# Filling products moved from the head into the conditioning chain, and the bias-row copy moved from ScalarE to VectorE

### Which function is being tuned?

```python
def _L0_cond_ref(x, embedding, W0, b0, W1, b1, W2, b2, weight, bias_k):
    h = jax.nn.gelu(embedding @ W0 + b0, approximate=False)
    h = jax.nn.gelu(h @ W1 + b1, approximate=False)
    att = jax.nn.softmax((h @ W2 + b2) / T, axis=-1)
    agg_w = jnp.einsum('bk,koi->boi', att, weight[..., 0])
    agg_b = att @ bias_k
    out = jnp.einsum('boi,bih->boh', agg_w, x) + agg_b[:, :, None]
    return out

x = x + _L0_ffn_ref(_L0_cond_ref(x, cond_128, ...), ...)
x = x + _L1_ffn_ref(_L1_cond_ref(x, cond_128, ...), ...)
```

### What does the change do?

At the head `keep_busy` issues seven products instead of nine. One more is issued in each of the two waits for the GELUs, and one more in the wait behind the bias-row product. The copy of `arow` out of PSUM goes from ScalarE's queue to VectorE's, behind the mixing matrix and ahead of the copy of `attb`. On TensorE the first chunk of tile 0's mixing (`mix(0, 0)`) now stands ahead of the product that spreads the bias rows. In step 0 the four mixing chunks of tile 1 now stand ahead of `base_part(0, 1, True)`, the product with `Wlo` of weight block 1.

```diff
@@ ScalarE
-            act.wait_ge(mm_cond, 8)
-            nc.scalar.copy(arow, arow_bank).then_inc(arow_copied, 1)
             act.wait_ge(consts, 3)
             split_w(0, 0)
             split_y_quarter(0)
@@ VectorE
             last.then_inc(m_ready, 1)
+            dve.wait_ge(mm_cond, 8)
+            nc.vector.tensor_copy(arow, arow_bank).then_inc(arow_copied, 1)
             dve.wait_ge(mm_cond, 7)
             nc.vector.tensor_copy(attb[:, :, :].rearrange("p s k -> p (s k)"), atts_bank).then_inc(att_copied, 1)
@@ TensorE
-            keep_busy(9, unread, nc.const_aps.tensor(1.0, (P, P), F32))
+            keep_busy(7, unread, nc.const_aps.tensor(1.0, (P, P), F32))
             pe.wait_ge(consts, 1)
             pe.wait_ge(cond_in, 16)
             mm(psG[:, 0:NB], w0s, emb, start=True, stop=True).then_inc(mm_cond, 1)
@@
-            keep_busy(1, unread)
+            keep_busy(2, unread)
             pe.wait_ge(act_cond, 1)
             mm(psW[:, 0:NB], w1s, hidden0, start=True, stop=True).then_inc(mm_cond, 1)
-            keep_busy(1, unread)
+            keep_busy(2, unread)
@@
             mm(arow_bank, att_turned, bias_diag[0:2 * MODES, :], start=True, stop=True).then_inc(mm_cond, 1)
-            keep_busy(2, unread)
+            keep_busy(3, unread)
+            mix(0, 0)
             pe.wait_ge(arow_copied, 1)
             mm(row_banks[0], one_tile(0, P), arow, start=True, stop=True).then_inc(mm_cond, 1)
-            for c in range(NC):
+            for c in range(1, NC):
                 mix(0, c)
@@ step 0
                     base_part(0, 0, True)
                     base_part(0, 2, False)
-                    base_part(0, 1, True)
                     for c in range(NC):
                         mix(1, c)
+                    base_part(0, 1, True)
```

### What does the profiler show before the change?

One profiled execution on the slowest core, in us unless ns is written; L12 is line 12 of the kernel. 1 busy time (PEld: TensorE's weight loads), 2 busy tenths in 40 slices (PEclk: granted clock), 3 DMA queues, 4 the chain that ended last, 5 costly groups with the idle time before them and its releaser, 6 DMA issues.

```text
span 290.4 us, 5341 instructions; the slowest of 8 cores (287.8 to 290.4 us)
## 1 busy us (share of the span) xinstructions
PE 285.1 (98%) x1715; PEld 277.1 (95%) x1715; DVE 166.3 (57%) x526; ACT 60.8 (21%) x140; POOL 101.2 (35%) x144
## 2 busy tenths in 40 slices
PE   8989999999999999999999999999999999999995
PEld 8879998999999999999999999999999999999994
DVE  0599537757656583724576473654727538285461
ACT  2477621111311020205531001010100101001000
POOL 3089940564343473343529430210303003030300
PEclk9999999999999999999999999999999999999999
DMA  6999291634072304748660591927829085400412
GB/s 175 297 326 354 77 340 48 193 112 104 0 152 87 129 26 120 216 148 140 167 201 0 140 161 73 190 37 166 135 82 203 17 208 90 137 10 1 146 71 75
DMA packets 30187, 38.85 MB, mean 134 GB/s; under 512 B 10496, under 2 KB 21328, under 8 KB 30160
## 3 DMA queue, kind: packets, MB, share of 16 engines
q1 hardware_dynamic: 29840, 38.03, 49.9%
q10 hardware_dynamic: 320, 0.48, 0.8%
HBM read 30.11 MB, written 8.40 MB: 133 GB/s over the span
## 4 chain that ended last, share of the span: by engine, by line
PE 97%; DVE 1%; issue 1%; DVEq 0%
PE psB L1024 62%; PE psT L1003 10%; PE psB L1050 8%; PE psB L1127 8%; PE psT L987 4%; PE psT L1057 4%; PE psB L987 1%; DVE Wlo L745 1%; PE psB L1037 0%; DVE Y L708 0%; PE psT L1066 0%; DVE outb L769 0%; PE psB L1101 0%; DVEq L96 0%; PE psB L1098 0%
## 5 line engine op out<-in xcount | busy, mean ns | idle before, releaser
L1024 PE MATMUL psB<-Whi,Yhi 128*128 128x384 f32 (+1 forms) x336 | 82.4, 345 | 0.0
L1024 PE MATMUL psB<-Wlo,Yhi 128*128 128x384 f32 (+1 forms) x336 | 80.4, 339 | 0.0
L1024 PE MATMUL psB<-Whi,Ylo 128*128 128x384 f32 (+1 forms) x336 | 80.2, 339 | 0.0
L1024 PEld LDWEIGHTS psB<-Whi,Yhi 128*128 128x128 f32 x336 | 59.9, 189 | 1.6 <-issue 0.2
L1024 PEld LDWEIGHTS psB<-Whi,Ylo 128*128 128x128 f32 x336 | 61.2, 188 | 0.0
L1024 PEld LDWEIGHTS psB<-Wlo,Yhi 128*128 128x128 f32 x336 | 61.1, 189 | 0.1
L442 POOL TENSOR_TENSOR res<-res,bias 128x256 f32<-128x256 f32 x32 | 23.0, 749 | 93.0 <-DMA res<-x_scratch 93.0
L897 DVE STREAM_TRANSPOSE HT<-weighted_low 32x32 f32<-32x32 f32 x176 | 35.6, 202 | 2.2
L769 DVE TENSOR_TENSOR outb<-psB,res 128x512 f32<-128x512 f32 (+1 forms) x33 | 20.8, 669 | 27.9 <-PE psB L1050 27.6
L420 POOL TENSOR_TENSOR Wlo<-stage,Whi 128x290 fp32r<-128x290 f32 (+1 forms) x28 | 30.6, 1125 | 15.3 <-DVE weighted_low L886 9.1
L1003 PE MATMUL psT<-taps,conv_x 128*128 128x128 f32 x256 | 31.1, 275 | 0.0
(11 more groups left out here) (128 smaller groups left out, 271.4 us busy)
## 6 DMA issues: line engine op xcount, KB each, us to landing
stage<-in_l0w SPq DMA_DIRECT2D x8, 580.5 KB, 14.7
stage<-in_l1w SPq DMA_DIRECT2D x8, 580.0 KB, 7.5
x_scratch<-outb SPq DMA_DIRECT2D x8, 512.0 KB, 3.4
conv_x<-x_scratch SPq DMA_DIRECT2D x16, 256.0 KB, 7.2
res<-x_scratch SPq DMA_DIRECT2D x8, 512.0 KB, 6.8
conv_x<-x_scratch SPq DMA_DIRECT2D x16, 254.0 KB, 8.4
out<-outb SPq DMA_DIRECT2D x7, 512.0 KB, 2.9
Xraw<-in_x SPq DMA_DIRECT2D x6, 512.0 KB, 5.6
```

Source lines behind the costliest of these rows:

```text
L1024: last = mm(psB[:, 3 * par + b, 0:cols], y, w[:, k, BANK0[b]:BANK0[b] + cols], start=(k == 0 and y is yh and w is Whi), stop=(k == KT - 1 ...
```

### What were the times without the change?

| | |
|---|---|
| median time of 3 runs | 291.61 us (291.59 to 292.02) |
| time of the profiled execution | 291.92 us |
| its span, slowest core | 290.4 us |
| spans of the eight cores | 287.8 to 290.4 us |
| TensorE matmul busy | 285.1 us (98%) |
| VectorE / ScalarE / GpSimd busy | 166.3 / 60.8 / 101.2 us |
| share of the chain that ended last | TensorE 97%, VectorE 1%, issue 1% |

### What was expected?

The prediction took TensorE, busy in 98% of the span, to bound the kernel. Its terms, 0.1 + 0.5 - 0.5 = +0.1 us, gave 291.7 us, range 291.1 to 292.3.

### Faster or slower?

The kernel needs nearly the same time, 0.43% more.

The changed kernel took 293.44 us (median of 22 executions, 291.32 to 298.47) where the kernel before took 291.70 us (22 executions, 291.17 to 292.31). The ratio is 1.0043, with a 95% interval of 1.0025 to 1.0062: slower.

A forecast was written before the change was run, and what follows sets the result against it.

The forecast's parts named there:

- the head: At the start: shorter filling gives back 0.7 us, two products in the GELU waits take 0.8; about 0.1 us worse.
- The landing of the condition data: After the first filling: data issued at 1.05 us lands 3.1 us later, at 4.15, leaving 0.7 us given back.
- The bias row: Its product, behind a mixing chunk, starts 0.9 us later; row copy ends near 15.3, first evacuation 0.5 us later.
- The reordering: Step 0: mixing tile 1 first covers TensorE's 0.49 us wait for weight block 1's low part; 0.5 us back.

### Why was the prediction wrong?

The prediction was 291.7 us, no change; measured were 293.44 us and a ratio of 1.0043 (1.0025 to 1.0062).

**The cause.** Seven filling products in place of nine, at the start of the program, leave more cores on the lower TensorE clock (1.2 GHz) for longer: in the traces 10 of 32 cores rose to the upper clock later than 9 us with seven, 2 of 32 with nine in a row. With seven in place of nine as its only change, the kernel before took 294.82 us against 291.61 (ratio 1.0104, 1.0071 to 1.0137); with nine put back in the changed kernel it took 290.85 us (0.9989, 0.9971 to 1.0007). Over all executions under 300 us whose core spans are on record, cores with a span of 291.2 us or more are 14 of 632 (2%) in the kernel before and 28 of 264 (11%) in the changed one. The slowest of eight cores sets the time: if each core had its chance independently of the others, an execution would hold at least one such core in 1 - 0.98^8 = 15% and 1 - 0.89^8 = 61% of cases (an estimate from these two shares). Counted were 13 of 79 and 20 of 33. That is why the median moved and the fastest executions (291.17 and 291.32 us) did not. Why two products fewer do it, by less filling in all or by an earlier start of the chain with its short products and waits, these runs do not tell apart.

**The step that failed: the head.** The prediction said that the shorter head gives back 0.7 us, that the two products in the GELU waits take 0.8 us, and that the head is therefore 0.1 us worse. For the slowest cores of the two profiles that sum was good: the mixing began at 14.06 us where it began at 13.95. But it took the lengths of the passes as fixed (a filling product is two passes) and gave the shorter filling no effect on the clock. A pass takes 0.22 us at the lower clock and 0.12 at the upper, and the number of filling products at the head changes on how many cores the clock rises late. The slowest core of the profile before, whose rows the sum used, was itself one that had risen late, at 10.50 us; the spans from 287.8 to 290.4 us on the page before, for equal work on all cores, were the sign of it. On the cores that rose by 7 us and so had the upper clock in the waits, the mixing begins at 12.1 to 13.0 us in the kernel before and at 11.6 to 12.4 us in the changed one (medians 12.69 and 12.20): there the head and the chain gained 0.5 us, where the prediction had a loss of 0.1. A core that rises at 12.7 us spans 291.2 us, at 20.1 us 294.2, at 26.4 us 296.4, where cores that rise by 6.7 us span about 288.5 if they do not fall back.

**The landing of the condition data.** The prediction named it and took 3.1 us from one core. On other cores it was 2.4 to 3.8 us. Where it was late TensorE stood idle for 0.2 to 0.8 us at the end of the seven products, on 14 of the 32 profiled cores of kernels with seven, and on none of 32 with nine in a row. The four cores that rose later than 11 us all had this gap. But the kernel before with its nine filling products divided, seven ahead of the wait for the condition data and two behind it, took 292.12 us (ratio 1.0000, 0.9973 to 1.0027), with 4 of 96 cores at 291.2 us or more where seven products alone had 12 of 64. That speaks against the gap by itself as the main cause; only one of its eight profiled cores showed the gap. How much the gap adds to the harm of seven products stays open.

**The bias row: right in kind, too small.** The product that spreads the bias rows now waits behind a mixing chunk. Predicted was that the first evacuation comes 0.5 us later. From the start of mixing it came 0.88 us later (1.70 against 0.82 us). The sum left out 0.17 us in which VectorE waited for its own row copy, and that copy ended at 15.59 us, not near 15.3; 0.11 us of this is the later start of mixing.

**The reordering: right, too small as well.** The mixing of tile 1 now covers the wait for the low part of weight block 1. Predicted was 0.5 us back. From the first base part to the first weight load behind both the mixing of tile 1 and the low part of block 1, it was 7.08 us (16.72 to 23.80) and is 5.98 us (17.62 to 23.60): 1.10 us back, since the idle time of 0.34 us ahead of weight block 2's part (at 19.69 us before) closed too. From the start of mixing on, the two terms together gained 0.31 us on the slowest cores of the two profiles. With nine products at the head and one in each GELU wait put back, and the rest of the change kept, the cores below 289.3 us without a loss of clock stood at 288.9 us (288.6 in the kernel before) and the whole kernel at a ratio of 0.9985 (0.9963 to 1.0007), which is no difference that this measurement can tell.

**What the prediction did not see: a gain.** In 184 of 632 core spans of the kernel before, the mean granted clock is below 0.9965, which in the traces is mostly a fall to 0.5 from about 13 to 16.5 us; those cores stand near 289.8 us. In the changed kernel it is 3 of 264, with only its head and GELU waits put back 1 of 80, with only nine products put back at its head 1 of 96, but in the kernel before with only the head and GELU waits changed 20 of 80. So the part of the change behind the GELU waits keeps the clock up there; which piece of it does (the third added filling product, the earlier mixing chunk or the moved row copy) was not tried. The shorter head hid this gain.

The Trainium skill, "TensorE: Matmul & The Clock Gate", Part 1, calls the cost of the ramp, the time at the lower clock at the start, below 1% of a typical span. The cores of the kernel before that rose by 7 us and did not fall back span 287.8 to 289.1 us, within 0.5% of each other, which goes with it. But in one execution of the changed kernel a core that rose at 26.39 us spans 296.4 us, 8.0 us (2.8%) above another core of that execution (288.4 us), so for the slowest of eight the measurement decides against it.

### What carries over to other kernels?

Filling products at the start do two jobs: they cover the wait for the first data (here 2.4 to 3.8 us), and their number changes how often the clock rises late (here on 10 of 32 profiled cores with seven, 2 of 32 with nine). Set their number by the core with the latest landing and the worst moment of the clock's rise (no run here tried more than nine), and compare all cores of many executions, since the slowest of eight turns a rare event into the median. When cores with equal work differ by 1% in span, find out why before summing durations from the slowest one: the length of one repeated instruction tells the clock.

### What did the runs show that was not expected?

- The clock's first rise came at 4.5 to 6.7 us on seven cores of one execution of the kernel before, and at 3.9 to 6.9 us on early cores over all kernels traced, though the cores of one execution do the same work; a late one came at 9.6 to 10.7 us, and with seven products as late as 26.4 us.
- Neither the busy share nor the granted clock column tells a late rise. On the core that rose at 20.08 us (from the kernel before with only the head and GELU waits changed) TensorE counts as busy for all 8.00 us from 12 to 20 us, with filling passes of 0.22 us, and the column reads 1.00, since no record precedes the rise:

```profile
12.00:20.00 8.00, 8.00 (x40) 6.74 (x40) 3.99 (x17) 2.64 (x4) 2.54 (x4) 1.00 0.97 307
```

- The landing of the same 72.5 KB of condition data ranged from 2.4 to 3.8 us from core to core.
